# Graph attention: one product per chunk for four heads, and own logits from bf16 one-hots with three-part node values

**Profile.** One profiled execution on the slowest core, in us unless ns is written; L12 is line 12 of the kernel. 1 busy time (PEld: TensorE's weight loads), 2 busy tenths in 40 slices (PEclk: granted clock), 3 DMA queues, 4 the chain that ended last, 5 costly groups with the idle time before them and its releaser, 6 DMA issues.

```text
span 8733.1 us, 105232 instructions
## 1 busy us (share of the span) xinstructions
PE 6444.2 (74%) x25864; PEld 4139.9 (47%) x25864; DVE 4774.1 (55%) x16593; ACT 2444.9 (28%) x7538; POOL 5036.4 (58%) x5286
## 2 busy tenths in 40 slices
PE   8977777789677787777776555556777777888882
PEld 4535555544455554444444333334444445666661
DVE  7974554554344443443443444445555556777778
ACT  4631111122011111111112122211222224666666
POOL 4656666600666665666665666666665645665560
PEclk9988777789788897888887776668888888999896
DMA  1013333334444443444445666653333325665562
GB/s 52 3 43 116 91 90 91 91 104 155 117 135 137 137 137 110 131 137 137 138 136 184 210 216 212 207 184 91 90 87 86 88 73 170 190 196 188 185 193 81
DMA packets 558315, 1139.35 MB, mean 130 GB/s; under 512 B 111607, under 2 KB 304092, under 8 KB 557598
## 3 DMA queue, kind: packets, MB, share of 16 engines
q0 software_dynamic: 248160, 657.14, 26.5%
q1 hardware_dynamic: 195886, 366.27, 12.1%
q10 hardware_dynamic: 113680, 109.21, 3.8%
HBM read 819.94 MB, written 312.26 MB: 130 GB/s over the span
## 4 chain that ended last, share of the span: by engine, by line
PE 42%; another core or an unknown queue 22%; issue 14%; DVE 13%; ACT 6%; ACTq 1%; DVEq 1%; DMA 1%; POOL 0%; SPq 0%; POOLq 0%
PE ps L1133 11%; PE ps L1355 5%; PE ps L1546 4%; PE ps L1325 4%; DVE AY L1813 3%; PE ps L1521 2%; PE ps L1532 2%; PE ps L1487 2%; PE ps L1516 2%; PE ps L1488 1%; DVE rows L1796 1%; PE ps L1121 1%; ACT wt L768 1%; PE ps L1179 1%
## 5 line engine op out<-in xcount | busy, mean ns | idle before, releaser
L1813 DVE TENSOR_TENSOR AY<-AY,ps 128x256 f32 (+1 forms) x4160 | 1737.5, 418 | 3172.0 <-remote 1707.7
L741 POOL DMA_INDIRECT g<-rel_d,edges x2487 | 2357.7, 948 | 1688.8 <-issue 674.2
L1133 PE MATMUL ps<-g,rows 128*128 128x256 f32 (+1 forms) x4160 | 1329.6, 441 | 270.4 <-DVE AY L1813 100.1
L1133 PE MATMUL ps<-g,oh 128*128 128x256 f32 (+1 forms) x4160 | 1392.3, 453 | 128.9 <-DVE oh L1796 45.3
L1133 PEld LDWEIGHTS ps<-g,rows 128*128 128x128 f32 x4160 | 842.7, 221 | 631.2 <-issue 378.6
L741 POOL DMA_INDIRECT g<-rows_d,edges x829 | 800.4, 965 | 518.4 <-issue 207.8
L1133 PEld LDWEIGHTS ps<-g,oh 128*128 128x128 f32 x4160 | 865.8, 227 | 397.8 <-issue 213.5
L741 POOL DMA_INDIRECT g<-in_x,edges x829 | 791.8, 955 | 426.8 <-issue 210.6
L1355 PE MATMUL ps<-AY,turned 128*128 128x512 f32 x1568 | 843.1, 666 | 192.0 <-ACT turned L768 89.2
L2086 DVE TENSOR_REDUCE AY<-ps 128x4 f32<-128x512 f32 x832 | 570.3, 686 | 297.6 <-PE ps L1521 211.4
L768 ACT ACTIVATE wt<-ps 128x512 f32<-128x512 f32 (+1 forms) x448 | 250.0, 558 | 1451.9 <-remote 568.2
(11 more groups left out here) (385 smaller groups left out, 10275.9 us busy)
## 6 DMA issues: line engine op xcount, KB each, us to landing
rel_d<-wt ACTq DMA_DIRECT2D x392, 256.0 KB
turned_d<-AY SPq DMA_DIRECT2D x104, 512.0 KB
wt<-turned_d SPq DMA_DIRECT2D x104, 512.0 KB
AY<-marks_d SPq DMA_DIRECT2D x104, 512.0 KB
rel_d<-g SPq DMA_DIRECT2D x49, 1024.0 KB
g<-rel_d,edges POOLq DMA_INDIRECT x2487
marks_d<-oh SPq DMA_DIRECT2D x104, 256.0 KB
marks_d<-rows SPq DMA_DIRECT2D x104, 256.0 KB
```

The costliest lines, as they stand in the source:

```text
L741: pool.indirect_dma_start(out=g[:, j, 0:width], out_offset=None, in_=table, in_offset=bass.IndirectOffsetOnAxis(ap=edges[:, word, c:c + 1] ...
L1133: ins = pe.matmul(sum_slot(order, j), one_hot_at(j % OHS), g[:, j, 0:width], start=True, stop=True)
L1813: dve.tensor_tensor(tile_at(A, t, width), tile_at(A, t, width), sum_slot(order, j), ALU.add)\
```

**Starting point.**

| what | value |
|---|---|
| time, median of 3 runs | 7528.06 us (7522.02 to 7532.08) |
| span of the profiled execution | 8733.1 us |
| PE busy | 6444.2 us (74%) |
| DVE busy | 4774.1 us (55%) |
| ACT busy | 2444.9 us (28%) |
| POOL busy | 5036.4 us (58%) |
| mean granted TensorE clock | 0.840 |

**Computes.**

```python
h = (x @ W).reshape(n, H, F)                       # H = 4, F = 64
a_src = jnp.sum(h * att_src[None], axis=-1)
a_dst = jnp.sum(h * att_dst[None], axis=-1)
e = jax.nn.leaky_relu(a_src[src] + a_dst[dst], 0.2)
m = jax.ops.segment_max(e, dst, num_segments=n)
ex = jnp.exp(e - m[dst])
denom = jax.ops.segment_sum(ex, dst, num_segments=n)
alpha = ex / (denom[dst] + 1e-16)
msg = h[src] * alpha[..., None]
out = jax.ops.segment_sum(msg, dst, num_segments=n)
```

**Change tried.** The four per-head products of a chunk become one of 512 columns. For this, ScalarE writes the turned logit rows four times, each time scaled by a mask that leaves one head's rows. The turned one-hots are stored in bf16. The table of destination logits and running maxima is kept in three parts: a value, what is left after its upper 16 bits are subtracted, and what is left after that again; a product reads the upper halves of all three as bf16 (24 columns in place of 8). VectorE splits a bucket's maxima in two subtractions for each group, and sums the three parts of the own logits out of PSUM, where ScalarE copied them before.

```diff
@@ ScalarE
             def logit_rows(k):
                 act.wait_ge(s_lt, k + 1)
-                copy(spread_t[:, k % 2, :], ps[0:kr, 7, 0:P]).then_inc(s_ltc, 1)
+                for h in range(H):
+                    ins = act.activation(spread_t[:, k % 2, h * P:(h + 1) * P], ps[0:kr, 7, 0:P], ACT.Copy,
+                                         scale=head_mask[:, h:h + 1])
+                ins.then_inc(s_ltc, 1)
...
-                    if j == OWN_AT and 0 <= k < NGR:
-                        act.wait_ge(s_dm, k + 1)
-                        if k:
-                            act.wait_ge(s_l0, k)
-                        copy(own_row.rearrange("p s h -> p (s h)"), ps[:, 6, 0:2 * H * GR]).then_inc(s_own_row, 1)
@@ TensorE
-                for h in range(H):
-                    at = H * j + h
-                    ins = pe.matmul(o[:, h * P:(h + 1) * P], pick[:, at:at + 1].broadcast_to([kr, P]), spread_t[:, k % 2, :],
-                                    start=False, stop=(h == H - 1), skip_group_check=True)
-                ins.then_inc(s_spread, 1)
+                pe.matmul(o, pick[:, j:j + 1].broadcast_to([kr, P]), spread_t[:, k % 2, :],
+                          start=False, stop=True, skip_group_check=True).then_inc(s_spread, 1)
...
                     pe.wait_ge(s_turned_in[k % 2], 16 * (k // 2 + 1))
-                    pe.wait_ge(s_maxed, GR * (k + 1))
+                    pe.wait_ge(s_split, k + 1)
                     if k:
                         pe.wait_ge(s_own_row, k)
+                n = PARTS * 2 * H
                 for j in range(lo, hi):
-                    ins = pe.matmul(ps[:, 6, 2 * H * j:2 * H * (j + 1)], ohT[:, k % 2, j * P:(j + 1) * P],
-                                    node_l[:, bass.ds(buckets[j], 1), H:3 * H].rearrange("p o h -> p (o h)"),
+                    ins = pe.matmul(ps[:, 6, n * j:n * (j + 1)].rearrange("p (s h) -> p s h", s=PARTS),
+                                    ohT[:, k % 2, j * P:(j + 1) * P],
+                                    high[:, :, bass.ds(buckets[j], 1), :].rearrange("p s o h -> p s (o h)"),
                                     start=True, stop=True)
@@ VectorE
+            def max_rest(k, s):
+
+                link.ended()
+                ins = dve.tensor_tensor(tab[s + 1][:, :, H:2 * H], tab[s][:, :, H:2 * H], high[:, s, :, H:2 * H],
+                                        ALU.subtract)
+                if s == 0:
+                    link.begin(ins)
+                else:
+                    ins.then_inc(s_split, 1)
+
+            def own_logits(k):
+                if k:
+                    dve.wait_ge(s_l0, k)
+                dve.tensor_reduce(own_row, ps[:, 6, 0:PARTS * 2 * H * GR].rearrange("p (j s h) -> p j h s", j=GR, s=PARTS),
+                                  AX, ALU.add).then_inc(s_own_row, 1)
...
                         if 0 <= k:
                             dve.wait_ge(s_dm, min(k + 1, NGR))
                             link.ended()
+                        if 0 <= k < NGR:
+                            own_logits(k)
...
                         if j == 0:
                             top_logit(k, 1, tiles[k][0])
+                            max_rest(k, 0)
+                        if j == 1:
+                            max_rest(k, 1)
```

More of the change, by code:

```diff
@@ L74 @@
 PARTS = 3
-OWN_AT, EX_AT, SC_LAG, MM_LAG, ADD_LAG = 4, 7, 9, 11, 12
+EX_AT, SC_LAG, MM_LAG, ADD_LAG = 7, 9, 11, 12
 REDS = 8
@@ L151, in program @@
         marks_d = dram("marks_d", [NGR, P, GR * P])
-        turned_d = dram("turned_d", [NGR, P, GR * P])
+        turned_d = dram("turned_d", [NGR, P, GR * P], BF16)
         miss_d = dram("miss_d", [NGR, P, GR * P], BF16)
@@ L271, in program @@
         stats1, mv1 = small[:, 0:6], small[:, 8:10]
-        turned_st = Y[:, o2:o2 + 2 * GR * P].rearrange("p (b e) -> p b e", b=2)
-        o2 += 2 * GR * P
+        turned_st = Y[:, o2:o2 + GR * P].bitcast(BF16).rearrange("p (b e) -> p b e", b=2)
+        o2 += GR * P
         miss_st = Y[:, o2:o2 + GR * P].bitcast(BF16).rearrange("p (b e) -> p b e", b=2)
@@ L283, in program @@
         o3 += 3 * D
-        node_l = Y[:, o3:o3 + NT * 3 * H].rearrange("p (t h) -> p t h", h=3 * H)
-        o3 += NT * 3 * H
-        src_l, dst_l, max_l = (node_l[:, :, k * H:(k + 1) * H] for k in range(3))
+        node_l = Y[:, o3:o3 + NT * 2 * H].rearrange("p (t h) -> p t h", h=2 * H)
+        o3 += NT * 2 * H
+        src_l, dst_l = (node_l[:, :, k * H:(k + 1) * H] for k in range(2))
         assert o3 <= 2 * nb2 * D
@@ L295, in program @@
         o3 += OHR * P
-        ohT = wt[:, :, :, :].rearrange("p (b w) k d -> p b (w k d)", b=2)
+        ohT = wt[:, 0:2].rearrange("p w k d -> p (w k d)").bitcast(BF16).rearrange("p (b e) -> p b e", b=2)
         g_more = Y[:, o3:o3 + 2 * GR * W4].rearrange("p (s d) -> p s d", d=W4)
@@ L302, in program @@
         kr = GR * PARTS * H
-        spread_t = Y[0:kr, o3:o3 + P].bitcast(BF16).rearrange("p (s e) -> p s e", s=2)
-        o3 += P
+        spread_t = Y[0:kr, o3:o3 + H * P].bitcast(BF16).rearrange("p (s e) -> p s e", s=2)
+        o3 += H * P
         parts = Y[:, o3:o3 + kr].bitcast(BF16).rearrange("p (s n) -> p s n", s=2)
         o3 += kr
-        pick = Y[0:kr, o3:o3 + GR * H // 2].bitcast(BF16)
-        o3 += GR * H // 2
+        pick = Y[0:kr, o3:o3 + GR // 2].bitcast(BF16)
+        o3 += GR // 2
+        head_mask = Y[0:kr, o3:o3 + H]
+        o3 += H
         pick_f = Y[0:kr, o3:o3 + GR * H]
@@ L326, in program @@
         own_row = rflat[:, 0:2 * H * GR].rearrange("p (s h) -> p s h", s=GR)
+        n_tab = NT * 2 * H
+        tabs = rflat[:, 2 * H * GR:2 * H * GR + PARTS * n_tab]
+        tab = [tabs[:, k * n_tab:(k + 1) * n_tab].rearrange("p (t h) -> p t h", h=2 * H) for k in range(PARTS)]
+        high = tabs.bitcast(BF16).rearrange("p (s t h two) -> p s t h two", s=PARTS, t=NT, two=2)[:, :, :, :, 1]
+        max_l = tab[0][:, :, H:2 * H]
         def group_at(k):
@@ L454, in program @@
         s_dm = sem("s_dm")
+        s_split = sem("s_split")
         s_own_row = sem("s_own_row")
@@ L2075, in _ @@
             id4 = ident[0:kr, 0:kr].rearrange("r (j s h) -> r j s h", j=GR, s=PARTS)
-            pick4 = [v.rearrange("r (j h) -> r j h", j=GR) for v in (pick_f, pick)]
-            link(dve.tensor_tensor(pick4[0], id4[:, :, 0, :], id4[:, :, 1, :], ALU.add))
-            link(dve.tensor_tensor(pick4[1], pick4[0], id4[:, :, 2, :], ALU.add))
+            pick4 = pick_f.rearrange("r (j h) -> r j h", j=GR)
+            link(dve.tensor_tensor(pick4, id4[:, :, 0, :], id4[:, :, 1, :], ALU.add))
+            link(dve.tensor_tensor(pick4, pick4, id4[:, :, 2, :], ALU.add))
+            link(dve.tensor_reduce(head_mask, pick_f.rearrange("r (j h) -> r h j", j=GR), AX, ALU.add))
+            link(dve.tensor_reduce(pick_f[:, 0:GR], pick4, AX, ALU.add))
+            link(dve.tensor_copy(pick, pick_f[:, 0:GR]))
+            link(dve.tensor_copy(tab[0][:, :, 0:H], dst_l))
             link(dve.tensor_copy(max_l, src_l))
+            for s in range(PARTS - 1):
+                link(dve.tensor_tensor(tab[s + 1][:, :, 0:H], tab[s][:, :, 0:H], high[:, s, :, 0:H], ALU.subtract))
             dve.wait_ge(s_att_out, 16 * NT)
```

**After the run.** New time over old: 1.0231, so slower.

The changed kernel takes 7700.38 us (7694.94 to 7703.27, 4 runs) against 7525.21 us before on the same chip: 1.0231 times the time, 95% interval 1.0216 to 1.0245, 175 us slower. The forecast was 7490 us, with a range of 7425 to 7560 us.

The account below looks back on a forecast made before the run. The prediction took TensorE and VectorE to alternate as the attention loop's limit through a ring of three banks. Its terms, -100 + 60 + 8 = about -32 us and some 6 us more gained, gave 7490 us, range 7425 to 7560 us.

Parts of the forecast that it names:

- Merging the four products of a chunk: Attention loop, TensorE: one product streams the same 512 columns, only three hidden weight loads go; almost nothing gained.
- The shorter own-logit products: Attention loop, TensorE: bf16 own-logit products save 1.2 us a group; about 100 us leaves the path.
- the 6 us for weight loads: TensorE: weight loads no longer wait for the fp32 products, some 6 us more gained.
- the halved traffic: Turned one-hots: halved traffic changes little, as no row waits for it.
- ScalarE's extra copies: ScalarE loses one copy and gains three, off the path.
- slack: Attention loop, VectorE 75 to 78% busy: of 104 us added busy time, somewhat over half, 60 us, is charged.
- The own-logit products' wait for VectorE's second step: Attention loop, TensorE: products wait for VectorE's second step of the next group, perhaps 0.1 us a group, 5 to 10 us.
- The clock: TensorE, part of the slower case: a less busy TensorE is granted less clock; no size of its own.
- The way to the slower side: Reduces the real limit, 104 us of VectorE on path, TensorE stalled, less clock: near 7590 us; slower by over 0.2%: 0.21.

Follow-up runs that it names:

- the later profile: Kernel before the change, unchanged, profiled again beside the experiments: span 7538.2 us; that execution took 7540.32 us, against a median of 7527.36 us.

**Why the prediction was wrong.**

The change made the kernel 175 us slower (7525.21 to 7700.38 us) where 35 us of gain were forecast. The main cause is one new wait: TensorE's own-logit products of a group have to wait until VectorE, 94% busy in this loop even before, has split the maxima of that group in its second step of the next group. With the two subtractions kept but writing to a table that nobody reads, and the wait removed, the kernel took 7578.98 us: the wait is 121 us of the 175.

Point by point:

- Merging the four products of a chunk was to bring almost nothing, as one product streams the same columns. That held. With the merge alone the kernel took 7516.35 us, 11 us less. Four products of 128 columns took 0.23 us in the chain before and one of 512 takes 0.22 us after. The Trainium skill, "TensorE: Matmul & The Clock Gate", section "Back-to-back issue gap", gives N/2.4 + 2.5 ns for an isolated product at the full clock; by it the estimate is 216 ns for 512 columns and 223 ns for four of 128, and these rows agree with it, though they stand in a stream of products.

- The shorter own-logit products were to take about 100 us off the path, and some 6 us more for weight loads no longer waited for. This step failed. They did get shorter (in a busy stretch four take 0.09 us of the chain after, against 0.85 us before), but little came of it: with all of VectorE's added work and the wait taken away, the kernel took 7503.23 us, 22 us under the one before, and 11 us of that the merge brings alone. Theirs is about 11 to 13 us (21.5 less 11.0 us, each against the kernel before in its own runs, or 7516.35 less 7503.23), and the 6 us for weight loads, the halved traffic and ScalarE's extra copies are in the 22 us too: no run tells them apart. In the later profile VectorE was 94% busy in the loop before, so time saved on TensorE had little room to show. The 11.6% of the chain that their line held was no measure of what leaves with it.

- VectorE was said to have slack (75 to 78% busy), so that somewhat over half of its added 104 us, 60 us, would land on the path. The size was off. The operations cost near what was forecast, 0.33 us each against 0.365 and 0.358 us measured. The Trainium skill, "VectorE: DVE Perf Modes", section "The TRN2 errata", has (N+151)/0.96 ns for an addition in fp32, which makes an estimate of 361 ns for 196 elements; the row with 365 ns agrees. But the three operations cost 76 us on the path, of about 86 us that they occupy VectorE for (0.83 us in each of 104 groups, an estimate from the timeline of one). The slack was read from a profiled execution with a span of 8733 us, for a kernel that takes 7525 us: its loop took 12.8 us a group (7216.4 to 8551.8 us, and not the 7250 to 8460 us that the prediction names) where the later profile has 10.3, and the difference looked like idle time of VectorE.

- The own-logit products' wait for VectorE's second step was put at perhaps 0.1 us a group, 5 to 10 us in all. This is the step that cost most. TensorE stood 1.4 us in each group (89.3 us in 63 groups), and the wait cost 121 us. Two things were missed. In the group read from the trace TensorE had spread its third chunk (6802.34 us) before VectorE began to reduce the second (6802.55 us): it works ahead by nearly the whole ring of three banks. So a wait for VectorE's second step, asked for after TensorE's third spread, takes that lead away: the split was ready at 6803.50 us only. Then VectorE waits 0.65 us for the fourth bank, since TensorE has to catch up; over 104 groups that would be 68 us.

- The clock was named among the ways to the slower side, and given no term. It had one. With TensorE's stall filled by idle products, and the wait left in place, the granted clock in the loop went from 0.90 to 1.00 and the time from 7700.38 to 7643.41 us. So 57 us of the 121 came from the stretches at half rate (0.50: 1.2 in place of 2.4 GHz) that follow many of the stalls, and 64 us from the stall itself (7643.41 less 7578.98), near the 68 us above. The Trainium skill, "TensorE: Matmul & The Clock Gate", section "A second HAM failure mode: psum-queue depth-cycling", tells of a kernel whose clock swings between its two levels because TensorE idles briefly between bursts; the stretches at 0.50 and 1.00 in the changed kernel's trace agree.

The sum as it was measured: 64 us of stall, 57 us of clock, 76 us of VectorE's work, less 22 us that the merge and the shorter products give, is 175 us. The forecast's own sum had 8 us, nothing, 60 us and a gain of 106 us in these places. The way to the slower side that the prediction named had these parts, VectorE's full load, the wait and the clock, but put their total near 7590 us, 110 us too low.

What stays open: whether the split, done elsewhere or asked for one step later, would leave a gain. It was not tried. The kernel without the subtractions, the sum and the wait, which leaves out two of the three parts, was 22 us faster than the one before, so about 22 us is what there was to gain.

**What to carry to other kernels.**

Set the span of a profiled execution beside the timed runs before reading slack from it; a 16% longer one made VectorE, 94% busy in the loop, look a quarter idle. Where two engines alternate through a ring of buffers, price a new wait by how far the waiting engine runs ahead of the one it now waits for, not by the length of the operation it waits on. Here time taken off TensorE, whose partner was 94% busy, was worth 22 us, and time added to that partner was paid nearly in full, 76 of about 86 us.

**What the runs showed of the hardware.**

In the changed kernel, with a stall of TensorE of 1.4 us in each group of 12 us, its granted clock was 0.90 over the stretch from 6500 to 7250 us, with TensorE still 84% busy (630.29 of 750 us); in finer windows it was 1.00 or 0.50, and stretches at 0.50 began after some of these stalls and not after others. In the kernel without the wait TensorE was 82% busy (616.82 of 750 us) and the mean clock was 1.00. So here the busy share of the loop did not tell the clock. Nor does the length of a gap alone: the kernel without the wait has gaps of 1.18 us ahead of a product in most groups and a few of up to 1.52 us, and its clock fell once in that stretch, to a mean of 0.58 from 6724 to 6728 us, after a gap of 1.30 us; after the gaps of 1.39, 1.50 and 1.52 us it did not. What is shown is that work put into the one gap ahead of the own-logit products brought the full clock back. Why the gaps of these two kernels differ in what follows them stays open.
